# The first combination opens the second attention's block instead of having its own stage

### Which function is being tuned?

```python
# first layer's experts: 64 experts, 4 for each token
out = zeros((T, h)).at[token_idx].add(perm_y * perm_probs[:, None])
x = x + out
# second attention: 16 heads of 64, keys and values from the context
q = (layernorm(x) @ w_q).reshape(B, Q, 16, 64).transpose(0, 2, 1, 3)
k = (ctx_1024 @ w_k).reshape(B, Kl, 16, 64).transpose(0, 2, 1, 3)
v = (ctx_1024 @ w_v).reshape(B, Kl, 16, 64).transpose(0, 2, 1, 3)
attn = softmax(einsum('bhqd,bhkd->bhqk', q, k) * 64 ** -0.5)
x = x + einsum('bhqk,bhkd->bhqd', attn, v).transpose(0, 2, 1, 3).reshape(B, Q, 1024) @ w_o
```

### What does the change do?

The combination stage goes away as a stage of its own. Its gathers, adds, norm, transposes and the last 18 key and value groups stand at the head of the second attention's block, on the same engines. The gathers signal by row tile, and VectorE adds and takes the norm's statistics a row tile at a time, with a drain behind each add. The two copies of the transposed norm go to ScalarE and VectorE. The key and value groups use the score banks and, as store buffers, part of a tile that the attention writes later; two waits guard them. The gathers share their landing tile with those of the second batch, which wait for the first batch's adds. The synchronizing engine issues the attention's opening loads as before, behind the load of the first batch. Three of the four tiles of the attention's output lie over tiles of the early stages, whose lifetime is longer now.

```diff
-    def __init__(self, nc, st, c, d, first, last, banks):
+    def __init__(self, nc, st, c, d, first, last, banks, buffers):
         self.nc, self.c, self.d, self.first, self.count, self.banks = nc, c, d, first, last - first, banks
         s = st.sems("kv_made kv_out kv_saved0 kv_saved1 kv_saved2 kv_saved3")
         self.made, self.out, self.saved = s["kv_made"], s["kv_out"], [s[f"kv_saved{i}"] for i in range(4)]
-        self.buf = [st.sb(f"kv{i}", [P, S]) for i in range(4)]
+        self.buf = buffers
...
+    def wait_saved(self, engine):
+        for i in range(4):
+            engine.wait_ge(self.saved[i], 16 * len(range(i, self.count, 4)))
...
-def combine0_stage(nc, c, io, d):
...
+        first = c["x2_first"]
+        kv = KeyValue(nc, st, c, d, KV_EARLY, 4 * ITEMS, [bank for pair in ps_s for bank in pair], [pT[1][:, 0, t, :] for t in range(NT)])
...
             @block.sync
+                    if n == KV_EARLY // 4:
+                        kv.wait_saved(sp)
...
+                sp.dma_start(first, d["x1"][0].rearrange("(t p) f -> p t f", p=P)).then_inc(s["first_in"], 16)
                 load_weights(0)
                 load_kv(0)
                 load_kv(1)
...
             @block.gpsimd
+                for r in range(R):
+                    nc.gpsimd.indirect_dma_start(out=rows[:, r, :], out_offset=None, in_=d["y0"],
+                                                 in_offset=bass.IndirectOffsetOnAxis(ap=c["slots0"][:, 0, r:r + 1], axis=0),
+                                                 ).then_inc(s[f"first_rows{r // TOP0}"], 16)
+                pool.wait_ge(s["first_added"], 1)
                 for u in range(STEPS + 1):
...
             @block.tensor
+                kv.make(pe, kv.count)
+                pe.wait_ge(s["first_added"], 2)
+                for k in range(KD):
+                    for t in range(NT):
+                        op = nc.tensor.transpose(ps_t[k][:, t * P:(t + 1) * P], xn[:, t, k * P:(k + 1) * P], c["ident"][:, :])
+                    op.then_inc(s["first_turned"], 1)
+                pe.wait_ge(s["first_out"], KD)
                 for g, bank in enumerate((ps_o, ps_p)):
                     project(0, g, bank)
+                pe.wait_ge(kv.out, kv.count)
...
             @block.vector
+                    if t == 0 and pair == 1:
+                        kv.wait_saved(dve)
...
+                dve.wait_ge(s["first_in"], 16)
+                for t in range(NT):
+                    dve.wait_ge(s[f"first_rows{t}"], 16 * TOP0)
+                    for j in range(TOP0):
+                        i = t * TOP0 + j
+                        nc.vector.scalar_tensor_tensor(out=first[:, t, :], in0=rows[:, i, :], scalar=c["weights0"][:, 0, i:i + 1],
+                                                       in1=first[:, t, :], op0=ALU.mult, op1=ALU.add)
+                        nc.vector.drain()
+                    op = nc.vector.bn_stats(nb[0][:, t, :], first[:, t, :])
+                op.then_inc(s["first_added"], 1)
+                nc.vector.drain()
+                for part in range(2, 8):
+                    op = layer_norm_part(nc, part, first, *nb, xn, 1e-5)
+                op.then_inc(s["first_added"], 1)
+                dve.wait_ge(s["first_turned"], 2)
+                nc.vector.tensor_copy(xT[0][:, 1, :], ps_t[1][:, :]).then_inc(s["first_out"], 1)
...
             @block.scalar
+                kv.take(act, kv.count)
+                kv.leave(act, kv.count - 1)
+                act.wait_ge(s["first_turned"], 1)
+                nc.scalar.copy(xT[0][:, 0, :], ps_t[0][:, :]).then_inc(s["first_out"], 1)
...
+        c["o"], c["ctx"], w_kv = st.sb("o", [P, B, NT, D]), st.sb("ctx", [P, B, KD, S]), st.sb("w_kv", [P, 2 * KD, HEADS * DH1])
+        c["wk"], c["wv"] = w_kv[:, 0:KD, :], w_kv[:, KD:2 * KD, :]
+        with nc.cleanup_on_exit():
+            for stage in (project_stage, masked_attention_stage, route0_stage, experts0_stage):
+                stage(nc, c, io, d)
         with ExitStack() as late:
             st = Store(nc, late, "late")
-            c["o1"] = [st.sb(f"o1{i}", [P, HEADS * DH1 // P, S]) for i in range(B)]
+            c["o1"] = [c["ctx"][:, :, :, :].rearrange("p b k s -> p (b k) s"),
+                       w_kv[:, :, :].rearrange("p k (a s) -> p (k a) s", s=S),
+                       c["o"][:, :, :, :].rearrange("p b (t a) f -> p (b t) (a f)", a=2),
+                       st.sb("o13", [P, HEADS * DH1 // P, S])[:, :, :]]
```

More of the change, by code:

```diff
@@ L651, in leave @@
             target = self.d["kT1"][item][:, g // 3, :]
-        act.dma_start(target, self.buf[i % 4][:, :]).then_inc(self.saved[i % 4], 16)
+        act.dma_start(target, self.buf[i % 4]).then_inc(self.saved[i % 4], 16)
     def take(self, act, n=1):
@@ L659, in take @@
                 act.wait_ge(self.saved[i % 4], 16 * (i // 4))
-            self.nc.scalar.copy(self.buf[i % 4][:, :], self.banks[i % len(self.banks)][:, :]).then_inc(self.out, 1)
+            self.nc.scalar.copy(self.buf[i % 4], self.banks[i % len(self.banks)][:, :]).then_inc(self.out, 1)
             if i >= 1:
@@ L663, in take @@
             self.next_take = i + 1
+    def wait_saved(self, engine):
+        for i in range(4):
+            engine.wait_ge(self.saved[i], 16 * len(range(i, self.count, 4)))
     def finish(self, act):
         self.leave(act, self.count - 1)
-        for i in range(4):
-            act.wait_ge(self.saved[i], 16 * len(range(i, self.count, 4)))
+        self.wait_saved(act)
 def route0_stage(nc, c, io, d):
@@ L685, in route0_stage @@
         ps_l, ps_p = st.ps("l"), st.ps("p")
-        kv = KeyValue(nc, st, c, d, 0, KV_EARLY, [st.ps(f"k{i}") for i in range(2)])
+        kv = KeyValue(nc, st, c, d, 0, KV_EARLY, [st.ps(f"k{i}") for i in range(2)],
+                      [st.sb(f"kv{i}", [P, S])[:, :] for i in range(4)])
         logits = ps_l[:, 0:NT * E0].rearrange("p (t e) -> p t e", t=NT)
@@ L1072, in attention_stage @@
                     "turned evac_d evac_a pv o_copied "
-                    "x1_in rows added ln ln_turned ln_out x2_saved")
+                    "x1_in rows added ln ln_turned ln_out x2_saved first_in first_rows0 first_rows1 first_rows2 first_rows3 first_added first_turned first_out")
         wq = st.sb("wq", [P, KD, HEADS * DH1])
```

### Where does the old version spend its time?

One profiled execution on the slowest core, in us unless ns is written; L12 is line 12 of the kernel. 1 busy time (PEld: TensorE's weight loads), 2 busy tenths in 40 slices (PEclk: granted clock), 3 DMA queues, 4 the chain that ended last, 5 costly groups with the idle time before them and its releaser, 6 DMA issues. The chain is left out here.

```text
span 1541.5 us, 23302 instructions
## 1 busy us (share of the span) xinstructions
PE 1400.4 (91%) x7248; PEld 922.5 (60%) x7248; DVE 796.0 (52%) x2250; ACT 657.5 (43%) x1444; POOL 552.5 (36%) x733
## 2 busy tenths in 40 slices
PE   6769999989793999998599999999999989999997
PEld 4446666656562777776244444444444747667786
DVE  6857777755740333330467677677566475411111
ACT  2436666643231223322356666666666021332121
POOL 1067877730664000003265736634344001222111
PEclk9979999999996999999899999999999989999999
DMA  6786554513554888986532212210100521111440
GB/s 204 228 212 194 149 200 162 160 36 123 182 214 165 269 281 284 285 281 194 219 100 88 77 55 73 66 55 29 55 28 1 127 93 69 43 45 58 147 160 23
DMA packets 178711, 209.45 MB, mean 136 GB/s; under 512 B 27493, under 2 KB 152201, under 8 KB 178608
## 3 DMA queue, kind: packets, MB, share of 16 engines
q1 hardware_dynamic: 143536, 154.07, 32.1%
q10 hardware_dynamic: 26624, 33.56, 6.0%
q0 software_dynamic: 8448, 20.55, 4.2%
HBM read 125.63 MB, written 85.03 MB: 137 GB/s over the span
## 5 line engine op out<-in xcount | busy, mean ns | idle before, releaser
L1187 POOL TENSOR_SCALAR a_prob<-a_prob,a_recip 128x512 f32<-128x512 f32 x256 | 174.9, 695 | 208.4 <-DVE a_recip L1311 207.9
L1355 ACT ACTIVATE a_prob<-a_ps_s,a_nmax 128x512 f32<-128x512 f32 x256 | 174.3, 686 | 88.2 <-DVE a_nmax L1306 80.5
L414 POOL TENSOR_SCALAR a_low<-a_low,a_nmax 128x512 f32<-128x512 f32 x256 | 174.1, 698 | 56.5 <-DVE a_nmax L471 56.2
L1306 DVE TENSOR_REDUCE a_nmax<-a_ps_s 128x1 f32<-128x512 f32 x256 | 163.6, 680 | 59.0 <-PE a_ps_s L1224 58.9
L494 ACT ACTIVATE a_pT<-a_ps_t 128x512 f32<-128x512 f32 x256 | 150.3, 601 | 101.2 <-PE a_ps_t L434 91.9
L1233 PEld LDWEIGHTS a_ps_t<-c_ident,a_prob 128*128 128x128 f32 x1024 | 110.3, 141 | 104.5 <-issue 61.6
L434 PE MATMUL a_ps_t<-c_ident,a_low 128*128 128x128 f32 x1024 | 155.5, 275 | 1.6 <-POOL a_low L414 1.6
L1233 PE MATMUL a_ps_t<-c_ident,a_prob 128*128 128x128 f32 x1024 | 141.1, 281 | 5.2 <-POOL a_prob L1187 4.7
L434 PEld LDWEIGHTS a_ps_t<-c_ident,a_low 128*128 128x128 f32 x1024 | 129.2, 142 | 25.8 <-POOL a_low L414 4.2
L981 DVE COPY e_xT<-e_ps_x 128x512 f32<-128x512 f32 x64 | 44.2, 691 | 180.6 <-PE e_ps_x L897 180.6
L1318 DVE COPY a_pT<-a_ps_t 128x512 f32<-128x512 f32 x128 | 88.3, 690 | 86.8 <-PE a_ps_t L1233 86.4
(11 more groups left out here) (260 smaller groups left out, 2188.6 us busy)
## 6 DMA issues: line engine op xcount, KB each, us to landing
scratch_xe<-a_blank SPq DMA_DIRECT2D x36, 512.0 KB, 4.5
e_rows<-scratch_xe SPq DMA_DIRECT2D x64, 256.0 KB, 4.0
e_w<-in_L_ffn_w SPq DMA_DIRECT2D x64, 256.0 KB, 2.8
scratch_y<-e_y ACTq DMA_DIRECT2D x64, 256.0 KB, 3.9
e_w<-in_L_ffn_w SPq DMA_DIRECT2D x64, 128.0 KB, 3.3
a_kT<-scratch_kT SPq DMA_DIRECT2D x16, 512.0 KB, 3.5
a_v<-scratch_v SPq DMA_DIRECT2D x16, 512.0 KB, 4.5
late_o<-in_L_ffn_inter_w SPq DMA_DIRECT2D x8, 1024.0 KB, 5.0
```

The source lines that it names most:

```text
L414: nc.gpsimd.tensor_scalar(low[u % LOW][:, :], low[u % LOW][:, :], -1.0, nmax[:, u:u + 1], ALU.mult, ALU.add).then_inc(s["shifted"], 1)
L1187: nc.gpsimd.tensor_scalar(prob[w % PROBS][:, h, :], prob[w % PROBS][:, h, :], recip[:, 2 * w + h:2 * w + h + 1], 1.0, ALU.mult, ALU.mult). ...
L1306: nc.vector.tensor_reduce(nmax[:, 2 * u + h:2 * u + h + 1], ps_s[u % 2][h][:, :], AX, ALU.max, negate=True).then_inc(s["maxed"], 1)
L1355: nc.scalar.activation(prob[u % PROBS][:, h, :], ps_s[u % 2][h][:, :], ACT.Exp, bias=nmax[:, 2 * u + h:2 * u + h + 1], accum_out=total[:, ...
```

### How long did it take before?

| | |
|---|---|
| median of three runs | 1542.43 us |
| the profiled execution's own time | 1543.22 us |
| its span in the profile | 1541.5 us |
| busy in the span: TensorE, VectorE, ScalarE, GpSimd | 1400.4, 796.0, 657.5, 552.5 us |
| TensorE's granted clock over the span, share of full | 0.964 |
| last expert store issued | 704.70 us |
| combination's block, first matmul | 707.69 us |
| sixteen gathers of the combination issued | 708.4 to 727.4 us |
| a gather's time to landing, least, median, most | 2.7, 3.9, 5.8 us |
| eighteen stores of keys and values | 256 KB each, 2.9 us to landing |
| attention's opening loads: wq in four parts, first two items of keys and values, one batch of x, three weights | 4 x 256 KB, 4 x 512 KB, 512 KB, 3 x 1024 KB |
| time to landing of wq's parts, and of the three weights | 8.1 us; 9.5, 11.5 and 11.4 us |

### What did the forecast say?

The prediction took a chain, not one engine's total, to bound the kernel around the change. Scores 13.6 us earlier, 2 us given back for later landings: 1542.4 - 13.6 + 2 = 1530.8 us, range 1525.5 to 1536.5 for 8 times in 10.

### Faster or slower?

Run time stayed within half a per cent, down by 0.27%.

The changed kernel took 1536.30 us, the median of 12 runs, beside 1540.96 us for the kernel before, also 12 runs. The ratio is 0.9973, with a 95% interval of 0.9962 to 0.9985: faster, by 4.7 us and not by the 11.6 us forecast. The range of the prediction, 1525.5 to 1536.5, ends 0.2 us above the median. The profiled execution took 1535.78 us, its span is 1534.0 us (1541.5 before).

What follows compares the result with a forecast made beforehand.

Steps and rivals of the forecast that it cites:

- The norm ends six us sooner, as three row tiles are added while the last gathers are under way: After the last landing at 733.3, adds and statistics end at 736.0, the rest of the norm takes 5.3 us: 741.3.
- The block starts where it did: At the head of the second attention's block: loads start at 708 beside gathers and stores; no added cost ahead of it.
- Block's end, wait for wq and the second copy fall away: Between norm and first projection: transposes and two side-by-side copies take 2.7 us, to 744.0; wq is already there.
- Projections and last scaling take 4.4 us at full clock: Before the first scores: projections 3.8 us (1.88 per four matmuls, not 3.78), last copy 0.6; scores near 748.4.
- Two us for stores and gathers that land later: While the groups are made, traffic rises from 222 to 368 GB/s with the early loads; later landings cost 2 us.
- strongest way to the other side: At the groups: stores landing after 8 to 11 us delay TensorE to 756, kernel 1545 us; chance of slower 0.03.
- The attention behind it is the same work: From the first scores on, attention and tail are the same work; the sum has no term for them.

### Why was the prediction right in its direction and wrong in its size?

The forecast was 1530.8 us: 13.6 us less up to the first scores, 2 us given back for transfers that land later. Measured were 1536.3 us, 4.7 us less (ratio 0.9973); the profiled executions differ by 5.7 us between the block's first matmul and the first scores (54.3 us before, 48.6 after), and lose 1.0 us ahead of that matmul.

**The main cause.** About seven MB of opening loads now start together with the stores of the last 18 key and value groups and with the gathers. A store of 256 KB then lands after 6.0 to 6.2 us and not 2.9, ScalarE copies the groups through four buffers and waits for them ahead of 13 of 18 copies, so that its last copy starts 39.7 us after the block's first matmul and not 33.0, and its copy of half the transposed norm stands behind that backlog. The projection waited for it 5.5 us. With 5.6 MB of the loads held back until the last group was copied out, and nothing else changed, the kernel took 1531.06 us, a ratio of 0.9919 (0.9893 to 0.9945) against 0.9973 (0.9962 to 0.9985) for the changed kernel: that is about the forecast gain, and the scores started 40.9 us after the block's first matmul where the forecast had 40.7. That these two agree so closely is partly luck: the norm ended 1.0 us later than forecast, and transposes and copies took 1.9 us instead of 2.7.

**The steps, one by one.**

- *The norm ends six us sooner, as three row tiles are added while the last gathers are under way* (transposes from 747.2 to 741.3): right but for 1 us. They started at 742.3. The last rows did not land later than before in spite of the traffic (adds of the last tile at 733.51, all adds from 733.32 before), and four adds with their drains and the statistics took 2.7 us. The tail of the norm took 6.1 us where the forecast had 5.3.
- *The block starts where it did* (708, taken without a reason): the forecast put no cost on the way into the block. TensorE was idle 4.84 us between the last expert's matmul and the block's first one, and 3.81 before; the trace names the clean-up of the early stages, which the change moved to that place. It is the same in all six kernels with the change, and no run took it away.
- *Block's end, wait for wq and the second copy fall away* (projection at 744.0): this step failed. The forecast asked only whether TensorE was through with the groups (740.6 before, 741.9 after) and took ScalarE, which copies them, to be free at the same time. ScalarE's copies go on until 747.8, three groups behind TensorE, and it was free for the norm's copy at 748.2. With both copies on VectorE, the same traffic and the same backlog, the projections started 36.8 us after the block's first matmul (41.3 in the changed kernel), and the kernel took 1532.18 us, ratio 0.9929 (0.9907 to 0.9952). So it is ScalarE's order, not the norm.
- *Projections and last scaling take 4.4 us at full clock*: they took 7.3, so this step failed too; it took the clock that the groups had run at. TensorE had nothing to do from 743.4 to 748.9 and was granted 0.50, the level of 1.2 GHz, in the first projection. With added matmuls in that wait it took 4.3 and 4.4 us. So the wait for ScalarE is paid twice, 5.0 us as a wait and 2.9 as clock: 13.6 - 5.0 - 2.9 = 5.7, what the trace shows behind the block's first matmul. Less the 1.0 us on the way in, 4.7 are left. This meets the 4.7 us of the medians more closely than two executions can show: the two profiled spans differ by 7.5 us, 1.2 of it ahead of the last expert's end and 1.7 behind the first scores.
- *Two us for stores and gathers that land later*: this is the term of the sum that was mis-sized. The two items above make it 7.9 us. The forecast even had the ring of buffers, as its strongest way to the other side: four buffers hold a round of four groups when stores take 8 to 11 us, and TensorE would then end its groups near 756. TensorE ended them at 741.9; the engine held was ScalarE. The stores took 6.0 to 6.2 us, and the four buffers were too few already at that. At a pace of 1.72 us a group (the copies of the kernel before) a buffer comes up again after four groups, 6.9 us, and its store is issued when the next group's copy starts, 1.7 us in; 5.2 us are left to land, an estimate from that pace. 2.9 and 3.9 us fit into that, 6.0 do not. The 5.2 us could have been worked out from the trace of the kernel before, and its loads of 8 us and more in a stretch of 368 GB/s lay beyond it; a flat 2 us was put in its place.
- *The attention behind it is the same work*: right within 1.1 us. First to last score took 425.2 us before and 424.1 after, and the first projection that runs behind the first scores took 3.61 us before and 2.45 after, which is the size of the difference.

**What was not the cause.** It is not that the memory could not carry the load: with eight store buffers the stores landed later still (7.0 to 7.2 us), the groups were copied on TensorE's pace, and the kernel took 1533.56 us, ratio 0.9939 (0.9917 to 0.9962). The groups' last copy started 32.7 us after the block's first matmul. Part of what it lacks against the kernel with the loads held back is again the clock, 3.56 us for the first projection instead of 1.98.

The page "DMA: Bandwidth & Descriptors" of the Trainium skill says, in its section "Issuing engines are not separate DMA queues", that transfers started by the scalar, sync or gpsimd engine end up on the same 16 DMA engines and interleave there. The traces agree: loads of the sync engine's queue raised the landing time of the scalar engine's stores from 2.9 us to 6.0 and 6.2 us, and it was 3.6 to 3.9 us with most of them held back. The same page of the Trainium skill advises, in its section "Rules for kernel authors", to issue a DMA early and to wait for it late, so that it overlaps with compute. Here that advice, followed for all the loads, cost time: the weights of the tail are first used after 1190 us, and starting the held loads early made the kernel about 0.5% slower than starting them 23 to 32 us later (0.9973 against 0.9919).

What stays open: what the clean-up costs where it stands now and would cost elsewhere; why the backlog's end differed by 1.4 us between executions of kernels with the same transfers (39.7 to 41.1 us after the block's first matmul), and which of the opening loads weigh most; only all behind the first item of keys and values were held together.

### What carries over to other kernels?

When loads are moved forward into a stretch that stores through a ring of buffers, work out the ring's slack first (buffers times pace, less the delay to issue) and compare it with the landing time under the new traffic; the chain may then go through the engine that feeds the ring. Hold back whatever is not needed soon, or put the work of the chain on an engine that has no such wait in front of it. A wait that leaves TensorE idle is to be priced with the clock that may follow it, here 5.0 + 2.9 us. What closed a stage that is taken away, such as a clean-up, moves to another place and is to be priced there, here 1.0 us.

### What did the runs show of the hardware?

- Kernels with the same work ahead of the first projection differ in its clock, in one trace of each. With the loads held, TensorE was idle 1.72 us before the transposes and 0.78 behind them, and the first projection took 1.98 us; with eight buffers it was idle 2.72 and 0.79 us, and it took 3.56, at a granted 0.52. With transposes and five added matmuls running for 5.3 us and then 2.70 us idle, it took 1.98 again.
- In the full stretch (364 GB/s) the first batch's sixteen indirect gathers landed in 5.9 us (median; 3.9 before), and the adds of the last row tile started 26.0 us after the block's first matmul where all adds had started at 25.6, while the stores of ScalarE's queue went from 2.9 to 6.0 us and more.
- Between the last expert's matmul and the first matmul of the next block TensorE was idle 3.81 us in the kernel before and 4.84 or 4.85 us in six kernels in which the clean-up of the early stages stands there.
